# Graph network layers: the first graph's input requested ahead of two weights, and a split first query product

## What was changed

The first graph's four x blocks, which were all requested on SyncE's queue, are now requested two on SyncE's and two on ScalarE's, the latter ahead of Wv and Wo. The two groups of six dummy turns behind the weight turns are gone (the 14 at the start stay). Graph 0's query product gets a function of its own, `first_query`: it goes to bank BO0 in place of BQ, multiplies high weights by high x first, then high weights by low x behind a wait on x's low part, then low weights by high x behind a wait for each of the two low parts. The copies that read the query take that bank for graph 0.

```diff
+        def q_bank(g):
+            return BO0 if g == 0 else BQ
...
-            def load_blocks(p, c):
-                for j in range(P // Q):
+            def load_blocks(p, c, parts=range(P // Q)):
+                for j in parts:
...
-            load_blocks(0, 0)
+            load_blocks(0, 0, range(2))
...
+            def first_query():
+
+                x_hi, x_lo = x_pair(0)
+                pe.wait_ge(w_hi_set, C)
+                pe.wait_ge(xT_hi_set, 1)
+                for d in range(C):
+                    cols = slice(d * P, (d + 1) * P)
+                    dst = q_bank(0)[:, d * N:(d + 1) * N]
+                    for k in range(C):
+                        pe.matmul(dst, wqk_hi[:, k, cols], x_hi[:, k, :], start=(k == 0), stop=False)
+                    pe.wait_ge(xT_lo_set, 1)
+                    for k in range(C):
+                        pe.matmul(dst, wqk_hi[:, k, cols], x_lo[:, k, :], start=False, stop=False)
+                    for k in range(C):
+                        pe.wait_ge(w_ready, k + 1)
+                        mm = pe.matmul(dst, wqk_lo[:, k, cols], x_hi[:, k, :], start=False, stop=(k == C - 1))
+                mm.then_inc(q_made, 1)
...
-            keep_busy(6)
             query_weights((BZ0[:, 0:D], BV[:, 0:D]))
             pe.wait_ge(vo_in, 32)
             turn_weight(wv_s, wv_ps, range(C))
-            keep_busy(6)
-            pe.wait_ge(w_hi_set, C)
-            query(0, 0)
+            first_query()
             pe.wait_ge(wvT_out, 1)
...
             act.dma_start(wk_s[:, :, :], Wk.rearrange("(c p) e -> p c e", p=P)).then_inc(qk_in, 16)
+            for j in range(2, P // Q):
+                act.dma_start(x_blocks[j * Q:(j + 1) * Q, 0, :, :, :],
+                              x[0].rearrange("(i r) (j k q) -> j r i k q", r=Q, k=C, q=Q)[j])\
+                   .then_inc(blocks_in[0], 16)
             for w, s in ((Wv, wv_s), (Wo, wo_s)):
...
-                act.activation(flat(qT_hi), q_ps[:, :], ACT.Copy).then_inc(q_hi_set, 1)
+                act.activation(flat(qT_hi), q_bank(c)[:, :], ACT.Copy).then_inc(q_hi_set, 1)
...
-                low(flat(qT_lo), q_ps[:, :], flat(qT_hi)).then_inc(q_lo_set, 1)
+                low(flat(qT_lo), q_bank(c)[:, :], flat(qT_hi)).then_inc(q_lo_set, 1)
```

## What the kernel has to compute

```python
# layer 0
Q = x @ Wq; K = x @ Wk; V = x @ Wv
sc = jnp.einsum('bld,bmd->blm', Q, K) * scale
sc = jnp.where(adj == 0, -jnp.inf, sc)          # a row with no edge at all: 0
w = jax.nn.softmax(sc, axis=-1)
y = x + jnp.einsum('blm,bmd->bld', w, V) @ Wo + bo
x = layer_norm(y, gamma, beta)
# layer 1
for j in range(2):
    mask = (adj == j + 1)
    direct[j] = (mask / (mask.sum(-1) + 1e-13)) @ x
y = relu(concat(direct) @ W + b) + x
out = layer_norm(y, gamma1, beta1)
```

## Where the time went without the edit

| | |
|---|---|
| time, median of 3 runs | 363.91 us (363.66 to 365.17) |
| the profiled execution: its time, its span | 365.15 us, 363.4 us |
| busy: TensorE, VectorE, ScalarE, GpSimd | 96%, 92%, 91%, 85% |
| DMA over the span | 58.75 MB, mean 162 GB/s |
| chain that ended last, by engine | PE 53%, ACT 12%, SyncE's queue 8%, DMA 7%, DVE 7% |
| idle of TensorE in the first 30 us, by releaser | ident 1.5 us, DVE wqk_lo 1.2 us, DMA wq_s 0.3 us |

### Profiler output for the unedited kernel

The page is one execution under the profiler, slowest core; times in us unless marked ns, Lnnn a source line. Parts: engine busy times, 40 slices in busy tenths (PEclk is TensorE's granted clock), DMA queues, the critical chain, the costliest instruction groups (busy, mean ns, idle before and its releaser), DMA issues.

```text
span 363.4 us, 10103 instructions
## 1 busy us (share of the span) xinstructions
PE 348.7 (96%) x2638; PEld 332.8 (92%) x2638; DVE 333.5 (92%) x1101; ACT 329.7 (91%) x840; POOL 307.5 (85%) x387
## 2 busy tenths in 40 slices
PE   7899999999999999999999999999999999999991
PEld 7898999989999999999999999999999999999780
DVE  1798699899999999999999999999999999999887
ACT  2578889899999999999999999999999999999963
POOL 0257679988989999999999999999999989989984
PEclk9999999999999999999999999999999999999998
DMA  8747446666667776676667676676666668663203
GB/s 203 217 116 175 103 143 150 171 178 166 188 164 178 174 173 188 163 189 178 184 150 189 174 180 174 180 188 168 177 175 173 178 171 190 181 157 89 59 9 107
DMA packets 134983, 58.75 MB, mean 162 GB/s; under 512 B 101168, under 2 KB 134960, under 8 KB 134960
## 3 DMA queue, kind: packets, MB, share of 16 engines
q1 hardware_dynamic: 133856, 57.44, 61.4%
q10 hardware_dynamic: 1104, 1.05, 0.9%
HBM read 34.60 MB, written 15.47 MB: 138 GB/s over the span
## 4 chain that ended last, share of the span: by engine, by line
PE 53%; ACT 12%; SPq 8%; DMA 7%; DVE 7%; issue 6%; POOL 5%; DVEq 0%; ACTq 0%; POOLq 0%
PE bank L383 12%; PE bank L379 12%; PE bank L380 12%; PE bank L436 9%; DMA prob_blocks<-prob_scratch 4%; SPq L256 3%; ACT square L654 3%; PE bank L455 3%; PE bank L456 3%; PE bank L460 3%; SPq L271 3%; ACT prob L685 2%; ACT y L641 2%; ACT maskT L664 2%; DMA x_blocks<-in_x_dram 1%
## 5 line engine op out<-in xcount | busy, mean ns | idle before, releaser
L641 ACT ACTIVATE y<-y,affine 128x256 f32<-128x256 f32 x122 | 66.3, 594 | 4.4 <-POOL affine L1260 4.4
L380 PE MATMUL bank<-w_hi,nb_hi 128*128 128x256 f32 x248 | 64.3, 281 | 0.0
L379 PE MATMUL bank<-w_lo,nb_hi 128*128 128x256 f32 x248 | 64.2, 281 | 0.0
L654 ACT ACTIVATE square<-y,ln_sum 128x256 f32<-128x256 f32 x122 | 61.3, 504 | 2.3 <-DVE y L942 1.1
L1297 POOL TENSOR_TENSOR x_bo<-x_s,bo_r 128x512 f32<-128x512 f32 x32 | 41.5, 1297 | 13.4 <-DMA bo_r<-in_L_gnn_bo_dram 10.0
L901 DVE TENSOR_SCALAR_CACHE_REDUCE mask_n<-adj_s 128x256 bf16<-128x256 int32 x128 | 51.4, 408 | 0.3
L383 PE MATMUL bank<-w_hi,nb_lo 128*128 128x256 f32 x248 | 49.8, 282 | 0.8 <-DVE nb_lo L887 0.8
L1254 POOL TENSOR_TENSOR rstd<-var_eps,minus_half 128x2 f32<-128x2 f32 x64 | 44.6, 698 | 5.0
L380 PEld LDWEIGHTS bank<-w_hi,nb_hi 128*128 128x128 f32 x248 | 46.7, 188 | 0.0
L379 PEld LDWEIGHTS bank<-w_lo,nb_hi 128*128 128x128 f32 x248 | 46.6, 188 | 0.0
L1284 POOL TENSOR_TENSOR h_lo<-h,h_hi 128x512 fp32r<-128x512 f32 x31 | 40.2, 1298 | 7.0 <-ACT h_hi L713 6.8
(11 more groups left out here) (154 smaller groups left out, 1239.2 us busy)
## 6 DMA issues: line engine op xcount, KB each, us to landing
x_blocks<-in_x_dram SPq DMA_DIRECT2D x128, 64.0 KB, 2.4
adj_s<-in_adj_dram SPq DMA_DIRECT2D x32, 256.0 KB, 3.0
x_s<-in_x_dram SPq DMA_DIRECT2D x32, 256.0 KB, 2.8
out_dram<-y SPq DMA_DIRECT2D x31, 256.0 KB, 2.2
prob_scratch<-prob SPq DMA_DIRECT2D x27, 256.0 KB, 2.2
prob_blocks<-prob_scratch SPq DMA_DIRECT2D x108, 64.0 KB, 2.2
mask_t<-mask_n SPq DMA_TRANSPOSE x64, 2.7
w_s<-in_L_gnn_W_dram SPq DMA_DIRECT2D x1, 512.0 KB, 5.0
```

What stands on the lines that cost most here:

```text
L379: pe.matmul(dst, a_hi, b_lo, start=(n == 0), stop=False)
L380: pe.matmul(dst, a_hi, b_hi, start=False, stop=False)
L641: act.activation(y, y, ACT.Identity, bias=affine[:, g % 2, layer, 0, t:t + 1], scale=affine[:, g % 2, layer, 1, t:t + 1]).then_inc(norm_se ...
L654: act.activation(square[:, T * layer + t, :], ends(layer, g)[t][:, 0:D] if g >= late(layer) else y[:, t, :], ACT.Square, scale=-float(D), ...
```

## Expected

Latency alone was taken to bound the start, TensorE the later part. At most 2.2 us gained, less 0.5 us given back, left 1.7 us: 363.91 - 1.7 = 362.2 us, 8 times in 10 between 361.2 and 363.7.

## Timing with the edit

The kernel needs nearly the same time, 0.43% less.

| | before | changed |
|---|---|---|
| time, median of 22 runs | 364.10 us (363.11 to 365.52) | 362.44 us (361.31 to 364.58) |
| the profiled execution: its time, its span | 365.15 us, 363.4 us | 361.85 us, 360.0 us |

The ratio is 0.9957, with a 95% interval of 0.9945 to 0.9970: the kernel is 0.43% faster, 1.6 us.

A forecast was written before the change was run, and what follows sets the result against it.

The forecast's parts named there:

- The start is bound by waits and the rest by TensorE, so what the start gives moves the rest.: Only latency bounds the start; later TensorE is the limit (100 of 100 us busy), so the start's gain moves everything after.
- x lands near 6.4 us and VectorE turns it near 6.7.: In the start, graph 0's x, let ahead of Wv and Wo, frees VectorE at about 6.7, 1.4 us before 8.12.
- Without the six dummies the product of Wq and Wk begins near 6.2 us and ends near 8.1.: In the start on TensorE, the 1.89 us weight product, from 6.77 before, begins near 6.2 without six dummy turns.
- The low parts of the query weights end near 9.5 us, and the query has 0.85 us left, so it ends near 10.4: 2.2 us gained at most.: Before the first query's end: low parts near 9.5 instead of 10.87, 0.85 us left against 1.6, end 10.4 rather than 12.6.
- 0.5 us is given back to VectorE's other work and graph 1's x.: Behind the first query, Wv's turn, VectorE's masks and graph 1's turn, its x not asked for earlier, cost 0.5 us.
- The removed dummies are little risk, since the clock was 1.00 through a stretch with 0.79 us of 2 busy.: On TensorE in the start, leaving out dummy turns hardly endangers the granted clock, 1.00 while busy 0.79 of 2 us.
- The way to a slower kernel: Wv lands at 9.5 us or later and holds the query.: In the start, late Wv and Wo delay the first query and the clock drops: about 365.0 us; chance of slower 0.05.

## Review

### Why the forecast time was right, and which steps were not

The main cause of the measured 1.6 us (ratio 0.9957) is the earlier request of x: VectorE turned graph 0's x at 6.89 us instead of 8.12, and with this part alone undone the ratio was 0.9995 (0.9978 to 1.0012), the gain gone, and the two intervals don't meet. The new order of the first query product adds to it: x requested ahead alone gave 0.9983, the new order alone 0.9985, and both together, dummies kept, 0.9961, about the sum of the two. The two single ratios have intervals that reach 1, so the split between them is rough. The left-out dummy turns gave no gain that the times could show (0.9961 with both groups put back, 0.9957 without); in the traces the first exponential is 0.73 us later with them.

- *The start is bound by waits and the rest by TensorE, so what the start gives moves the rest.* Right. Graphs 0 and 3 both reach their first exponential 1.76 us earlier, and the medians differ by 1.66 us. The forecast was 1.7. (In the two profiled executions the distance grows to over 3 us later on, which the medians don't have.)
- *x lands near 6.4 us and VectorE turns it near 6.7.* Nearly: it was turned at 6.89 us with no wait for it. The step before it, the second copy of Wq's turn, held VectorE. When x landed isn't in these rows; with the old query put into the changed kernel it was turned at 6.31 us without a wait, so there it had landed by then.
- *Without the six dummies the product of Wq and Wk begins near 6.2 us and ends near 8.1.* Wrong for this record: it ran from 6.74 to 8.71 us, no earlier than before (6.77). The turns of Wq and Wk ahead of it took from 5.06 to 6.73 us instead of 5.09 to 6.27, by a median of 421 ns a matmul record for Wq's instead of 273. That isn't the change's doing, as far as eight records tell: slow and quick turns are both seen with and without the early x, and with and without the dummies, and the granted clock's first record begins at 6.29 us here and at 5.33 us in the kernel before. Where the turns were quick (x ahead, dummies out, old query) the product began at 6.28 us, near the forecast.
- *The low parts of the query weights end near 9.5 us, and the query has 0.85 us left, so it ends near 10.4: 2.2 us gained at most.* The query ended at 10.85 us, 1.76 us earlier than before (12.61). The low parts ended at 9.63 us, only 0.13 us late though the product ended 0.6 us late, since ScalarE rounded the first half while TensorE was still at the product, which the forecast had put one behind the other. What was too small is the rest of the query: 1.22 us behind the low parts, not 0.85. With the new order alone, where TensorE did wait for the low parts (10.87 us), 1.14 us was left.
- *0.5 us is given back to VectorE's other work and graph 1's x.* Wrong: nothing was given back up to graph 3. VectorE went from masks to graph 1's turn without waiting (10.81 us against 12.05). So 2.2 - 0.5 came near the measured value by luck, through two errors of opposite sign, 0.44 too much and 0.5 too little.
- *The removed dummies are little risk, since the clock was 1.00 through a stretch with 0.79 us of 2 busy.* The outcome held, but the reason did not. The stretch was read with the dummies in it. With the dummies alone left out TensorE did 0.15 us of work in it, the granted clock fell to 0.50 from 13 to 16 us, and the kernel took 365.38 us, ratio 1.0045. In the changed kernel the early x and the new order filled that stretch, 1.96 of 2 us busy with the clock at 1.00; that, and not the 0.79 us read before, is what goes with the clock that held. With x late, the dummies out and the new query order kept, the mean granted clock was 0.992 or more in twelve runs, so no such fall came. Why is open: in the one profiled execution the product of Wq and Wk ran at half pace (634 ns a matmul instead of 379) and left TensorE no long idle stretch.
- *The way to a slower kernel: Wv lands at 9.5 us or later and holds the query.* It didn't come: Wv was turned at 8.54 us, as before (8.50), though requested one microsecond later.

The last point has a rule beside it. In the Trainium skill, page "DMA: Bandwidth & Descriptors", section "Issuing engines are not separate DMA queues", requests from several engines run on the same DMA engines and interleave, and using two issuers saves issue time only. This case agrees as far as it goes: the four blocks' issues end at 2.26 us instead of 3.26, Wv still lands in time, and what moved x by 1.23 us or more is this and its place ahead of 512 KB of weights. The two were not tried apart.

### What to carry to other kernels

In a latency-bound start, ask which transfer the longest wait ends with, and request it ahead of those that are needed later; where the steady part is full, the microsecond reaches the end almost whole. Before dummy work is taken out of TensorE, compute the idle stretch that is left without it, not the one that the profile shows with it in. And when several small parts are changed at once, try each alone and undo each: the part that brought nothing measurable here (the dummies left out) cost 1.6 us when it was done alone.

### What the runs showed of the hardware

The clock column of the profile can't be read at the start of a kernel. It shows 1.00 from 0 us on in all eight records, but the traces hold no record of the granted clock before its first rise, at 5.33 us in the kernel before, 6.29 us in the changed one, 4.53 to 6.16 us in five others and 9.70 us in the one with x put back. The pace of known instructions shows what the column doesn't: the 14 dummies at 1.5 to 4.8 us ran at a median of 417 to 421 ns in all eight, the same turns later on at 272 ns, and the slow product of Wq and Wk with x put back at 634 ns a matmul, against 379 ns elsewhere and 631 ns for the same shape under a recorded 0.50. So TensorE was at the 1.2 GHz level before the first record. From the first pair's start to the last pair's the turns of Wq and Wk took 0.71 to 0.80 us in four kernels' records (the kernel before, the dummies put back, the old query put back, the new query alone), 1.02 us with the dummies alone out, and 1.18 to 1.33 us in the other three (the changed kernel, x ahead alone, x put back): in the order of the rises, 4.53 to 5.33 us, 5.90 us, and 6.16 us or later. The Trainium skill, page "TensorE: Matmul & The Clock Gate", section "Part 1: The HAM clock gate (the 'warmup' mystery)", says that the moment at which the clock first rises depends on how the kernel's start falls against a free-running window, and so varies from run to run. The records agree that it varies: the first rise was recorded at 4.53 to 6.29 us in seven of them and at 9.70 us in the eighth, over kernels that start alike. No run here shows the window itself.

It follows that half a microsecond or more of a start like this one is chance, and one profile per kernel can't be used to weigh a half microsecond; the times of one kernel ranged over 1.5 to 3.4 us. Why they spread that far was not settled. From graph 4 on the records differ in which small waits they have.
